# Feed-forward, context mixing, expert choice and scatter of the first layers in one pipeline by batch

**Profile.** The page is one execution under the profiler, slowest core; times in us unless marked ns, Lnnn a source line. Parts: engine busy times, 40 slices in busy tenths (PEclk is TensorE's granted clock), DMA queues, the critical chain, the costliest instruction groups (busy, mean ns, idle before and its releaser), DMA issues. The chain is left out here.

```text
span 1187.9 us, 18637 instructions
## 1 busy us (share of the span) xinstructions
PE 915.3 (77%) x5578; PEld 605.2 (51%) x5579; DVE 567.6 (48%) x1207; ACT 424.1 (36%) x820; POOL 404.0 (34%) x741
## 2 busy tenths in 40 slices
PE   6688757867229999963777867997999978877773
PEld 5455536643216777742444523664666655545541
DVE  4778845644431222225899713221121225777764
ACT  4355532312003333312666522221222213555644
POOL 5656634422470000016776411110000022666550
PEclk9899978968559999985899887998999996887885
DMA  5690001000121111124710030001111110000002
GB/s 169 241 327 1 1 4 45 0 10 0 49 102 49 62 62 62 62 68 159 293 32 19 1 107 22 23 26 58 36 44 44 40 46 14 15 14 14 1 1 71
DMA packets 60183, 71.25 MB, mean 60 GB/s; under 512 B 8172, under 2 KB 51924, under 8 KB 60116
## 3 DMA queue, kind: packets, MB, share of 16 engines
q1 hardware_dynamic: 55507, 57.81, 14.6%
q0 software_dynamic: 4608, 12.59, 3.2%
HBM read 45.73 MB, written 24.64 MB: 59 GB/s over the span
## 5 line engine op out<-in xcount | busy, mean ns | idle before, releaser
L1566 PE MATMUL PS<-WE,tmp 128*128 x496 | 185.8, 518 | 0.0
L1219 DVE TENSOR_TENSOR tmp<-PS,tmp 128x352 f32<-128x352 f32 (+1 forms) x78 | 47.4, 608 | 261.6 <-ACT tmp L858 261.6
L543 POOL TENSOR_TENSOR tmp<-tmp,small 128x616 f32<-128x616 f32 x96 | 116.7, 1216 | 102.1 <-DVE small L995 101.5
L1566 PEld LDWEIGHTS PS<-WE,tmp 128*128 128x128 f32 x496 | 91.5, 194 | 60.4 <-issue 36.1
L858 ACT ACTIVATE tmp<-PS 128x352 f32<-128x352 f32 (+1 forms) x78 | 41.4, 531 | 218.8 <-PE PS L1566 218.8
L771 ACT ACTIVATE tmp<-PS 128x768 f32<-128x768 f32 x96 | 77.9, 811 | 115.5 <-PE PS L1390 114.9
L1388 PE MATMUL PS<-ident,tmp 128*128 128x128 f32 x384 | 69.2, 309 | 45.1 <-POOL rsx L530 26.1
L1586 PE MATMUL PS<-WE,tmp 128*128 (+1 forms) x418 | 101.0, 380 | 2.1 <-DVE tmp L1231 2.1
L1301 PE MATMUL PS<-ident,XN 128*128 128x128 f32 x240 | 48.4, 337 | 68.2 <-ACT XN L707 54.0
L508 POOL DMA_INDIRECT WE<-ys,slot_u x32 | 32.5, 1015 | 182.4 <-DMA ys<-tmp 172.7
L644 POOL DMA_INDIRECT xs<-tmp,slot_u x48 | 46.6, 971 | 121.7 <-DVE tmp L1206 112.0
(11 more groups left out here) (210 smaller groups left out, 1620.8 us busy)
## 6 DMA issues: line engine op xcount, KB each, us to landing
tmp<-xs SPq DMA_DIRECT2D x62, 128.0 KB, 2.0
ys<-tmp SPq DMA_DIRECT2D x62, 128.0 KB, 1.7
xs<-WE SPq DMA_DIRECT2D x4, 1536.0 KB, 9.5
WE<-in_L_w SPq DMA_DIRECT2D x16, 352.0 KB, 6.9
WE<-in_L_rgT SPq DMA_DIRECT2D x8, 512.0 KB, 10.0
WE<-in_L_ruT SPq DMA_DIRECT2D x8, 512.0 KB, 10.2
WE<-in_L_rdT SPq DMA_DIRECT2D x8, 512.0 KB, 10.3
X<-in_x SPq DMA_DIRECT2D x8, 256.0 KB, 6.8
```

Of the source, the lines that this page charges most:

```text
L543: pool.tensor_tensor(sc, sc, spread(mx[:, q], SK), ALU.add).then_inc(shifted, 1)
L1219: dve.tensor_tensor(HH[:, q, 0:F], PS[:, 2 * q + 1, 0:F], SL[:, q, 0:F], ALU.mult).then_inc(hh_ready, 1)
L1566: last = pe.matmul(PS[:, 2 * q + k, 0:F], XS[:, q, c], w, start=c == 0, stop=c == G - 1)
```

**Starting point.**

- median of 3 runs: 1191.1 us
- the profiled execution: 1189.59 us, span 1187.9 us
- PE busy: 915.3 us (77%)
- DVE, ACT, POOL busy: 567.6, 424.1, 404.0 us
- DMA: 71.25 MB, HBM written 24.64 MB
- PE busy, 320 to 340 us: 0.00 us
- granted TensorE clock, 300 to 360 us: 0.50
- granted TensorE clock, 380 to 500 us: 1.00
- GB/s, 180 to 240 us: 14

**Reference program.**

```python
x = x + xattn0(layernorm(x), ctx)      # 16 heads, 77 context rows, pad mask and bias
# the feed-forward with the row before:
xr = mu_r * x + (1.0 - mu_r) * x_prev;  xk = mu_k * x + (1.0 - mu_k) * x_prev
out = sigmoid(xr @ W_r.T) * (square(relu(xk @ W_k.T)) @ W_v.T)
# the context mixing: gelu(layernorm(x) @ ctx.T) @ ctx
# two experts of eight for each row:
scores = softmax(xf @ w_router.T)
expert_weights, expert_indices = top_k(scores, 2)
h = silu(xf @ w1[e]) * (xf @ w3[e]);  y = h @ w2[e]
out = sum(expert_weights * y[expert_indices])
...                                    # attention, shared and routed experts, attention, int8 layer
```

**Modification.** The stages f0, m1, r1 and the scatters become one stage f of twelve slots. In slot s the feed-forward's keys and gates of batch s are computed, its values of batch s-1, the mixing of s-2, logits and choice of two experts of s-3, ranks, slots and scatters of s-4. Ranks count from a running sum by expert (`base`), so `xs1` gives each expert a region of its own, 2176 rows, and the experts' tiles are read at row numbers from a table (`row_i`). The regions (137 tiles) are zeroed in the first attention, behind the expert weights; `xs2` is zeroed in stage f. ScalarE, not VectorE, normalises the rows in f, and the rows that are scattered are those that were transposed for the logits. ScalarE also takes the products with the row before, which GpSimd made; the sigmoid is computed from a tanh, and the mixing reads `ctxT` without a copy. The masked context values for the next attention are multiplied at the end of f.

```diff
+REGION = B * S + P
+F_SLOTS = B + 4
...
+        xs1_regions = nc.dram_tensor("xs1_regions", (E * REGION + P, D), F32, kind="Internal").ap()
+        BUFS = dict(e1=(xs1_regions, a["ys1"]), e2=(a["xs2"], a["ys2"]))
+        REGION_TILES = E * REGION // P + 1
+        ZEROED = 16 * (-(-SLOTS["e2"] // ZT) - (-REGION_TILES // ZT))
...
-            for buf, n in (("xs1", SLOTS["e1"]), ("xs2", SLOTS["e2"])):
-                for i in range(0, n, ZT):
-                    m = min(ZT, n - i)
-                    sp.dma_start(a[buf][i * P:(i + m) * P].rearrange("(i p) d -> p i d", p=P),
-                                 zeros[:, 0:m * D].rearrange("p (i d) -> p i d", i=m)).then_inc(slots_zeroed, 16)
+            xs1, xs2 = BUFS["e1"][0], BUFS["e2"][0]
+            def zero_rows(buf, tiles):
+
+                for i in range(0, tiles, ZT):
+                    n = min(ZT, tiles - i)
+                    sp.dma_start(buf[i * P:(i + n) * P].rearrange("(i p) d -> p i d", p=P),
+                                 zeros[:, 0:n * D].rearrange("p (i d) -> p i d", i=n)).then_inc(slots_zeroed, 16)
+
+            sp.wait_ge(stage_done, 4 * ST["setup"])
+            square(1, "L0_WkT")
+            square(2, "L0_WvT")
+            sp.dma_start(V, a["ctx"].rearrange("b k d -> k b d")).then_inc(ctx_loaded, 16)
+            sp.dma_start(WR[:, :, :], a["L1_wrT"].rearrange("(g p) n -> p g n", p=P)).then_inc(w_loaded, 16)
             for e in range(E):
                 for k, name in enumerate(("L1_w1", "L1_w3")):
                     sp.dma_start(l1_w(e, k), a[name][e].rearrange("(g p) f -> p g f", p=P)).then_inc(moe_loaded, 16)
                 w2 = a["L1_w2"][e]
                 sp.dma_start(l1_wd(e)[:, 0:2], w2[0:2 * P].rearrange("(c p) d -> p c d", p=P)).then_inc(moe_loaded, 16)
                 sp.dma_start(l1_wd(e)[0:F1 - 2 * P, 2], w2[2 * P:F1]).then_inc(moe_loaded, 16)
+            zero_rows(xs1, REGION_TILES)
             sp.wait_ge(stage_done, 4 * ST["a0"])
-            for k, name in enumerate(("L0_WrT", "L0_WkT", "L0_WvT")):
-                square(k, name)
-            sp.dma_start(V, a["ctx"].rearrange("b k d -> k b d")).then_inc(ctx_loaded, 16)
-            sp.wait_ge(stage_done, 4 * ST["f0"])
-            square(0, "L2_WT")
-            sp.dma_start(WR[:, :, :], a["L1_wrT"].rearrange("(g p) n -> p g n", p=P)).then_inc(w_loaded, 16)
+            square(0, "L0_WrT")
+            square(3, "L2_WT")
+            zero_rows(xs2, SLOTS["e2"])
...
+                def rows_of(i):
+
+                    if stage == "e2":
+                        return bass.ds(i * P, P)
+                    return bass.ds(sp.value_load(row_i[0:1, bass.ds(i, 1)], min_val=0, max_val=E * REGION), P)
...
+            def scatter_rows(b, t):
+
+                pool.wait_ge(slot_ready, b + 1)
+                for k in range(TOPK["e1"]):
+                    pool.indirect_dma_start(xs1[:, :], bass.IndirectOffsetOnAxis(ap=slot_u[:, k, b * T + t:b * T + t + 1], axis=0),
+                                            ND[b % 3][:, t], None).then_inc(sent1[b % 3], 16)
...
             triangle()
-            end_stage(pool, "r1")
-            pool.wait_ge(slots_zeroed, 16 * (-(-SLOTS["e1"] // ZT) - (-SLOTS["e2"] // ZT)))
-            scatter("e1", 0, 4)
             context_keys()
+            pool.wait_ge(slots_zeroed, 16 * -(-REGION_TILES // ZT))
+            for s in range(F_SLOTS):
+                if 0 <= s - 4 < B:
+                    scatter_rows(s - 4, 0)
+                if 0 <= s - 1 < B:
+                    deviations_and_shifts(F_NORM["ffn", s - 1], s - 1)
+                if 0 <= s - 2 < B:
+                    deviations_and_shifts(F_NORM["mlp", s - 2], s - 2)
+                if 0 <= s - 4 < B:
+                    scatter_rows(s - 4, 1)
+            end_stage(pool, "f")
             end_stage(pool, "e1")
...
+            def previous(b):
+
+                after(act, r_mixed, b)
+                for dst, k in ((tB, 5), (tA, 4)):
+                    for g in range(G):
+                        last = act.activation(dst[:, g], XT[:, b, g, 0:S], ACT.Copy, scale=vecs[:, k, g:g + 1])
+                last.then_inc(prev_ready, 1)
+
+            def square_relu(b):
+
+                act.wait_ge(k_psum, b + 1)
+                act.activation(krelu, PS[:, 1].rearrange("p (g s) -> p g s", g=G), ACT.Relu).then_inc(krelu_ready, 1)
+                act.drain()
+                after(act, v_sum, b)
+                act.activation(ksq, krelu, ACT.Square).then_inc(ksq_ready, 1)
+
+            def gate_tanh(b):
+
+                act.wait_ge(r_psum, b + 1)
+                after(act, r_used, b)
+                act.activation(rsig, PS[:, 0].rearrange("p (g s) -> p g s", g=G), ACT.Tanh, scale=0.5).then_inc(r_ready, 1)
+
+            def gelu(b):
+
+                act.wait_ge(g_psum, b + 1)
+                after(act, c_psum, b)
+                act.activation(gel, PS[0:SK, 2, 0:S], ACT.Gelu_apprx_tanh).then_inc(g_ready, 1)
+
+            for s in range(F_SLOTS):
+                if s == 0:
+                    previous(0)
+                if 0 <= s - 3 < B:
+                    xt_evacuate_at(F_NORM["mlp", s - 3], s - 3)
+                if 0 <= s - 2 < B:
+                    gelu(s - 2)
+                if s + 1 < B:
+                    previous(s + 1)
+                if s < B:
+                    square_relu(s)
+                if 0 <= s - 1 < B:
+                    after(act, xt_psum, F_NORM["ffn", s - 2] + 1 if s >= 2 else 0)
+                    normalise(F_NORM["ffn", s - 1], s - 1, XN)
+                if s < B:
+                    gate_tanh(s)
+                if 0 <= s - 1 < B:
+                    xt_evacuate_at(F_NORM["ffn", s - 1], s - 1)
+                if 0 <= s - 2 < B:
+                    b = s - 2
+                    after(act, sent1[b % 3], 16 * T * TOPK["e1"] * (b // 3))
+                    normalise(F_NORM["mlp", b], b, ND[b % 3])
+            act.wait_ge(logits_kept, 1)
+            act.activation(PR[:, :, :], LG[:, :, :], ACT.Exp).then_inc(powers_ready, 1)
+            end_stage(act, "f")
...
+            def mixes(b):
+
+                dve.wait_ge(prev_ready, b + 1)
+                for dst, prev, k, used, ready in ((xkT, tB, 3, k_psum, k_mixed), (xrT, tA, 2, r_psum, r_mixed)):
+                    after(dve, used, b)
+                    for g in range(G):
+                        last = dve.scalar_tensor_tensor(out=dst[:, g], in0=XT[:, b, g, 1:S + 1], scalar=vecs[:, k, g:g + 1],
+                                                        in1=prev[:, g], op0=ALU.mult, op1=ALU.add)
+                    last.then_inc(ready, 1)
+
+            def add_ffn(b):
+
+                dve.wait_ge(v_sum, b + 1)
+                dve.wait_ge(r_ready, b + 1)
+                dve.scalar_tensor_tensor(out=rv, in0=rsig, scalar=1.0, in1=PS[:, 6].rearrange("p (t d) -> p t d", t=T),
+                                         op0=ALU.add, op1=ALU.mult).then_inc(r_used, 1)
+                dve.drain()
+                dve.scalar_tensor_tensor(out=x_of(b), in0=rv, scalar=0.5, in1=x_of(b), op0=ALU.mult, op1=ALU.add)
+
+            def add_mlp(b):
+
+                dve.wait_ge(c_psum, b + 1)
+                dve.tensor_tensor(x_of(b), x_of(b), PS[:, 3].rearrange("p (t d) -> p t d", t=T), ALU.add).then_inc(c_taken, 1)
+
+            def first_of(logits, k, tiles):
+
+                dve.tensor_reduce(top[:, k, tiles], logits, AX.X, ALU.max)
+                dve.drain()
+                n = tiles.stop - tiles.start
+                dve.tensor_tensor(count[:, 0, tiles], logits, spread(top[:, k, tiles], E), ALU.is_equal)
+                dve.drain()
+                dve.tensor_tensor(count[:, 0, tiles], count[:, 0, tiles], repeat(rank8[:, :], n), ALU.mult)
+                dve.drain()
+                dve.tensor_reduce(first_rank[:, tiles], count[:, 0, tiles], AX.X, ALU.max)
+                dve.drain()
+                dve.tensor_tensor(hot[:, k, tiles], spread(first_rank[:, tiles], E), repeat(rank8[:, :], n), ALU.is_equal)
+                dve.drain()
+
+            def two_experts(b):
+
+                tiles = slice(b * T, (b + 1) * T)
+                dve.wait_ge(logits_psum, b + 1)
+                dve.tensor_copy(LG[:, tiles], PS[:, 4, 0:T * E].rearrange("p (t e) -> p t e", t=T)).then_inc(logits_copied, 1)
+                dve.drain()
+                first_of(LG[:, tiles], 0, tiles)
+                dve.scalar_tensor_tensor(out=count[:, 1, tiles], in0=hot[:, 0, tiles], scalar=NEG, in1=LG[:, tiles],
+                                         op0=ALU.mult, op1=ALU.add)
+                dve.drain()
+                first_of(count[:, 1, tiles], 1, tiles)
+                dve.tensor_tensor(taken[:, tiles], hot[:, 0, tiles], hot[:, 1, tiles], ALU.add).then_inc(pair_taken, 1)
+
+            def two_slots(b):
+
+                tiles = slice(b * T, (b + 1) * T)
+                slot = count[:, 3, tiles]
+                dve.wait_ge(rank_psum, b + 1)
```

(230 more changed lines are left out.)

240 lines of the change are left out of this document (65 added, 175 removed).

**Effect.** New time over old: 0.9764, so faster.

The kernel with the change took 1162.3 us (median of 4 runs, 1159.67 to 1165.07) beside 1191.3 us before: a ratio of 0.9764, 95% interval 0.9728 to 0.9799. That is 29 us less. The profiled execution took 1159.67 us, and its span is 30 us shorter.

A forecast was written before the change was run, and what follows sets the result against it. The prediction took the kernel as barrier-ended stages on one core, so a cut stage cuts the time: slots of 65, 38 and 23 us plus 5 and 9 give 140 us instead of 178, 38 less, hence 1153 us, range 1136 to 1170.

The forecast's parts named there:

- the step from the stretch to the time: One core runs stages ending with a barrier, so the 38 us cut after the first attention was claimed cut from the time.
- its sum over the slots: Pipeline from first attention to experts: 65, about 38 and about 23 us of slots, then 5 and 9 us behind.
- The stretch's length: From the first attention to the start of the experts' matmuls: 140 us in place of 178, so 38 us less.
- The four that fill it: First four of the pipeline's twelve slots, claimed to take about 38 us together.
- The five with scatters ahead of the feed-forward's deviations: The five full slots of the pipeline, at 13.1 us each, claimed to take 65 us.
- The three that empty it: Last three of the pipeline's twelve slots, claimed to take about 23 us together.
- The chain of a full slot: Steps in engine order set a full slot: values 1.97 us, add to transposes 6.8, ranks 1.3, scatters 2.5, normalising 0.5; 13.1 us.
- The rank arithmetic: VectorE's rank work in a full slot's chain, about 1.3 us by estimate.
- ScalarE's normalising: In a full slot's chain, some 0.5 us added because ScalarE normalises the rows.
- The end of the stage: Behind the slots, ahead of the experts: tables add 5 us, value blocks and result slots 9 us.
- The zeroing: 137 tiles of 128 KB, before 62, written in the first attention, landing long before 176 us; given no cost.
- The way to the other side: Slots stay serial with TensorE at half clock: twelve slots about 185 us, ending near 1210 us; chance of slower 0.03.

**Why the prediction came out as it did.**

It gave 1153 us with a range of 1136 to 1170, by a stretch between the first attention's end and the experts' first transposes that would be 38 us shorter; 1162.3 us was measured. The direction and the range held. What did not hold is the step from the stretch to the time: that what is cut from this stretch is cut from the time, with no charge for the experts' stage behind it. Of 36.4 us saved in the stretch, the experts' stage gave 7.4 back. That leaves 29.0 us, as measured, to within the 1 to 2 us by which the other stages differ. The stretch itself came out near its forecast partly by luck, as its parts missed both ways.

- **Main cause of the gain.** The stretch fell from 178.7 to 142.3 us. Before, GpSimd issued 32 scatters at 1.27 us each ahead of the experts' tiles; in these 41.9 us TensorE had 11.9 us of work. Now they are issued within the pipeline over the batches. With the pipeline kept but all scatters behind it, the stretch was 161.8 us and the kernel took 1179.6 us. So hiding the scatters gives 19.5 us of the 36, and 16.9 us come from the rest of the change: feed-forward, mixing and choice merged into one pipeline, with the steps moved to other engines and the weights loaded earlier. No run parts these. The prediction named the scatters alone as what is saved; its sum over the slots covers both, but has no term for the rest.
- **The stretch's length.** It was forecast at 140 us and was 142.3. The pipeline has twelve steps, one batch apart (slots). The four that fill it were given 38 us and took 38.9. The five with scatters ahead of the feed-forward's deviations were given 65 and took 59.8 (13.2, 11.9, 11.6, 11.9 and 11.3). The three that empty it were given 23 and took 25.7, and what follows was given 14 and took 17.9. The full slots' 5 us too much and the end's 7 us too little nearly cancel.
- **The chain of a full slot.** It was forecast at 13.1 us: TensorE's product for the values, 1.97 us, then 11.1 us from the add to the end of the transposes, with the rank arithmetic and two scatters ahead of the deviations. The trace has 253.85 - 244.34 = 9.5 us for the latter. The rank arithmetic, given 1.3 us by an estimate from no row, took 0.9 us, ScalarE's normalising was given 0.5 us more and took no longer than VectorE's, and add and statistics took 2.6 us, where they were 3.2. (The 6.8 us that the forecast took from the kernel before run to the end of the transposes; to their start it is 6.15.) The two scatters do stand in the chain, with 2.2 us: with all four issued behind the deviations the five slots took 49.4 us (10.0 to 10.3 each, the last 9.1), the stretch 131.9 us and the kernel 1149.9 us. And the loop does not close through the transposes: VectorE's statistics of the mixing wait for GpSimd to have read those of the feed-forward (until 251.07 us), then come the choice of two experts, the mixes and the next add at 256.26 us.
- **The end of the stage.** Tables, value blocks and result slots were given 14 us. From the last batch's slots at 302.0 us to the experts it took 17.9 us, since TensorE multiplies four value blocks at a granted clock of 0.50, the 1.2 GHz level, until 314.8 us, while the tables are done at 308.8. Before, the same blocks were multiplied for the most part while the scatters ran (from 309.6 to 316.7 and from 346.8 to 353.9 us, the scatters from 311.0 to 351.5). With two blocks moved into gaps of the last two slots the stretch was 4.9 us shorter and the kernel took 1157.7 us.
- **The missed term.** Nothing was charged for the experts' stage, where SyncE now reads each tile's row number from a table before it loads the tile. The read stands in SyncE's queue behind the store of an earlier result, which waits for that result, and it puts 0.64 and 0.81 us between the store and the load. Before the change a load landed 0.4 us before TensorE took the tile, so the delay is exposed: tiles took 4.47 us and not 4.22, and the stage took 7.4 us more. With the read made ahead of the store's wait the kernel took 1153.3 us, and with no read at all 1152.8 us, 9.0 and 9.5 us less. That is nearly the whole distance to the forecast 1153. The Trainium skill, "DMA: Bandwidth & Descriptors", section "Latency and other measured facts", gives a `tensor_load` a floor of about 600 ns; if the read of a row number is such a load, the 0.64 and 0.81 us here agree.
- **The zeroing.** The 137 tiles of the scatter's buffer, in place of 62 for both buffers, were held to be free. With the second buffer, zeroed behind them, it is 160. The issue of the 137 ran from 66.7 to 113.6 us in the first attention, which ended at 177.6 us and not 176.7, in reach of the 174.9 to 180.3 us that variants of the changed kernel with the same work there show. No cost can be seen there; it was not tried alone, nor were the 23 tiles zeroed at the head of stage f.
- **The way to the other side** was a pipeline at half clock, at 1210 us. It did not come about: the granted clock was 0.96 to 1.00 in the full slots, where four matmuls took 1.97 us, and half clock stood only at the head of the pipeline (3.75 us for the first four matmuls) and in the slots that empty it (0.50).

**What to carry to other kernels.**

When work is hidden in a pipeline, look at what stands ahead in each engine's queue: two scatters a slot ahead of a short step that others wait for cost 10 us of the stretch here and 12 us of the time, and with the same scatters behind it five slots took 49.4 us, where they took 48.4 with none. When a fixed address becomes one that is read from a table, charge the read to the queue that issues the transfer and put it ahead of that queue's waits; a loop whose loads land just in time has no room for 0.7 us. Work that is hidden under other work can come out when that other work is moved, as the value blocks did here. A gain counted to the end of a stage is only a gain in time if the following stages keep their pace.

**What the runs showed of the hardware.**

The first mixes of stage f took VectorE 4.95 us for four instructions, while GpSimd multiplied the context keys from 178.65 to 183.27 us; in later slots the same four took 1.67 us (timeline of the changed kernel):

```profile
178.65 4.62 POOL L525 TENSOR_TENSOR KBD<-ctxT,pairmask 128x1232 f32<-128x1232 f32 x2 [0.18 <-issue]
179.39 4.95 DVE L1126 SCALAR_TENSOR_TENSOR tmp<-XT,vecs,tmp 128x256 f32<-128x256 f32 x4 [1.25 <-ACT tmp L820]
...
242.76 1.67 DVE L1126 SCALAR_TENSOR_TENSOR tmp<-XT,vecs,tmp 128x256 f32<-128x256 f32 x4
```

The Trainium skill, "SBUF — State Buffer", section "SBUF: two separate sides", says that a VectorE operation with two inputs in SBUF and a GpSimd operation that reads SBUF take a shared port pair in turn, each for its whole instruction; the 3.3 us more here agree. Of the four only two were long, 1.77 and 2.46 us, and each ended 0.3 us behind a GpSimd instruction, at 181.16 and 183.55 us where GpSimd's ended at 180.89 and 183.27 (the two instructions of 2.24 and 2.42 us in the row above); the other two took 0.48 us each. It was not tried alone.
